# Row fetches shared by three engines, and VectorE in ScalarE's place

## The edit

SyncE and ScalarE each fetch half of the rows of the last 6 tiles (even positions) or 5 tiles (odd), so GpSimd fetches 122 or 123 tiles. The ids of those rows come as a second input, `row_ids`; VectorE clamps all of them ahead of the loop and turns them into byte offsets, which are stored in `byte_ids`. A group of register loads takes 32 offsets, where it took 16 ids. ScalarE's row fetches stand between its sigmoids. VectorE does ScalarE's copies, biases, gate scaling and inverse root (three Newton steps). Sigmoids now write into PSUM.

```diff
-SP_GROUP = 16
-SP_TILES = 2
+ROW_TILES = (6, 5)
+GROUP = 32
...
+NEWTON = 3
+ROOT_GUESS = 0x5F3759DF
...
     RING = 3
-    SP_TILE = TILES - SP_TILES
-    SP_GROUPS = SP_TILES * P // SP_GROUP
+    POOL_TILES = [TILES - n for n in ROW_TILES]
+    HALF = [n * P // 2 for n in ROW_TILES]
+    GROUPS = [n // GROUP for n in HALF]
...
@@ -67,7 +73,9 @@
 
 
         masked_emb = nc.dram_tensor("masked_emb", (V, D), F32, kind="Internal").ap()
-
+        table_bytes = masked_emb.bitcast(U8).rearrange("v b -> (v b)")
+        ROW = 4 * D
+        byte_ids = nc.dram_tensor("byte_ids", tuple(row_ids.shape), I32, kind="Internal").ap()
 
         rows = sb("rows", [P, 2, TILES, D])
...
@@ -234,36 +256,40 @@
                     const(w2[n * H1:(n + 1) * H1, n * H2:(n + 1) * H2], au_W2)
                 for n in range(8):
                     const(w3[n * H2:(n + 1) * H2, n:n + 1], au_W3)
+
+            sp.wait_ge(list_ready, 1)
+            sp.dma_start(byte_ids.rearrange("s n -> (s n)").rearrange("(p k) -> p k", p=P), id_list
+                         ).then_inc(list_stored, 16)
+            sp.wait_ge(list_stored, 16)
+            sp.dma_start(sp_ids[:, 0, :], byte_ids[0:1, 0:LIST_HALF]).then_inc(sp_ids_loaded[0], 16)
             sp.wait_ge(table_ready, 32)
-            with sp.Fori(0, S // 2) as i:
+            with nc.Fori(0, S // 2, engines=[mybir.EngineType.SP], hint_back_edge=True) as i:
                 for par in range(2):
                     s = 2 * i + par
 
+                    sp.dma_start(sp_ids[:, 1 - par, :], byte_ids[bass.ds(s + 1, 1), 0:LIST_HALF]
+                                 ).then_inc(sp_ids_loaded[1 - par], 16)
                     sp.wait_ge(ids_ready, s + 1)
                     sp.dma_start(ids_raw[:, par, :], ids[s + LOOKAHEAD]).then_inc(ids_loaded[par], 16)
-
-
-
-                    with nc.allow_non_contiguous_dma(reason="one id in a partition"):
-                        sp.dma_start(sp_ids[:, par, :], ids_ok[:, par, SP_TILE:TILES]
-                                     ).then_inc(sp_ids_ready[par], 16)
                     sp.wait_ge(rows_free, s + 1)
-                    sp.wait_ge(sp_ids_ready[par], 16 * i + 16)
+                    sp.wait_ge(sp_ids_loaded[par], 16 * i + 16)
                     sp.sem_inc(sp_begun, 1)
-                    for g in range(SP_GROUPS):
-                        _, row_ids = nc.values_load_multi_w_load_instructions(
-                            sp_ids[0:1, par, g * SP_GROUP:(g + 1) * SP_GROUP],
-                            engines=[mybir.EngineType.SP], min_val=0, max_val=V - 1,
+                    for g in range(GROUPS[par]):
+                        _, starts = nc.values_load_multi_w_load_instructions(
+                            sp_ids[0:1, par, g * GROUP:(g + 1) * GROUP],
+                            engines=[mybir.EngineType.SP], min_val=0, max_val=(V - 1) * ROW,
                             skip_runtime_bounds_check_because="VectorE clamps every id to the table")
-                        for n, row_id in enumerate(row_ids):
-                            lane, t = divmod(g * SP_GROUP + n, SP_TILES)
-                            sp.dma_start(rows[lane:lane + 1, par, SP_TILE + t, :],
-                                         masked_emb[bass.ds(row_id, 1), :]).then_inc(sp_gathered[par][g], 16)
+                        for n, start in enumerate(starts):
+                            lane, t = divmod(g * GROUP + n, ROW_TILES[par])
+                            sp.dma_start(rows[lane:lane + 1, par, POOL_TILES[par] + t, :].bitcast(U8),
+                                         table_bytes[bass.ds(start, ROW)].rearrange("(a b) -> a b", a=1)
+                                         ).then_inc(sp_gathered[par][g], 16)
             sp.wait_ge(result_ready, 1)
             sp.dma_start(out, result[:, :]).then_inc(stored, 16)
             sp.wait_ge(stored, 16)
...
@@ -280,7 +306,7 @@
                     pool.wait_ge(rows_free, 2 * i + par + 1)
                     pool.wait_ge(ids_ready, 2 * i + par + 1)
                     pool.sem_inc(gather_begun, 1)
-                    for t in range(SP_TILE):
+                    for t in range(POOL_TILES[par]):
                         pool.indirect_dma_start(rows[:, par, t, :], None, masked_emb,
                                                 bass.IndirectOffsetOnAxis(ids_ok[:, par, t:t + 1], 0)
                                                 ).then_inc(gathered[par][t // CHUNK_TILES], 16)
...
@@ -340,9 +366,11 @@
                     if c < CHUNKS - 1:
                         pe.wait_ge(gathered[par][c], (i + 1) * (16 * CHUNK_TILES))
                     else:
-                        pe.wait_ge(gathered[par][c], (i + 1) * (16 * (CHUNK_TILES - SP_TILES)))
+                        pe.wait_ge(gathered[par][c], (i + 1) * (16 * (CHUNK_TILES - ROW_TILES[par])))
                         for q in sp_gathered[par]:
-                            pe.wait_ge(q, (i + 1) * (16 * SP_GROUP))
+                            pe.wait_ge(q, (i + 1) * (16 * GROUP))
+                        for q in act_gathered[par]:
+                            pe.wait_ge(q, (i + 1) * (16 * GROUP))
                     if c >= 2:
                         pe.wait_ge(chunk_times_query, s * CHUNKS + c - 1)
...
@@ -432,60 +460,79 @@
                           emb[1:V, :].rearrange("(a b) d -> a (b d)", a=32)).then_inc(table_ready, 16)
             act.wait_ge(zero_ready, 1)
             act.dma_start(masked_emb[0:1, :], zero_row[:, :]).then_inc(table_ready, 16)
+            act.wait_ge(list_stored, 16)
             for c in range(CHUNKS):
                 act.wait_ge(query_turned, c + 1)
                 act.activation(queryT[:, c * COLS:(c + 1) * COLS], turned[:, c % 2, :], ACT.Copy
                                ).then_inc(queryT_ready, 1)
 
-            def step(i, par):
...
-            with act.Fori(0, S // 2) as i:
-                for par in range(2):
-                    step(i, par)
+            def sigmoid(n, s, w, z):
+
+
+                half = slice(w * WIDE, (w + 1) * WIDE)
+                act.activation((turned if w % 2 == 0 else z1_ps)[:, :, :].rearrange("p k c -> p (k c)"),
+                               z[:, half], ACT.Sigmoid, bias=shift[:, n:n + 1], scale=rstd[:, n:n + 1]
+                               ).then_inc(sigmoid_done[n], 1)
+
+            def sigmoids1_early(s):
+                act.wait_ge(shift_ready[0], s + 1)
+                sigmoid(0, s, 0, z1)
+                sigmoid(0, s, 1, z1)
+
+            def sigmoids1_late(s):
+                for w in (2, 3):
+                    act.wait_ge(h_ready[0], s * K1 + 2 * (w - 1))
+                    sigmoid(0, s, w, z1)
+
+            def sigmoids2(s):
+                act.wait_ge(shift_ready[1], s + 1)
+                sigmoid(1, s, 0, z2)
+                sigmoid(1, s, 1, z2)
+
+            def fetch_list(s, par, count):
+                act.wait_ge(rows_free, s + 1)
+                act.wait_ge(act_ids_loaded[par], 16 * count)
+                act.sem_inc(act_begun, 1)
+
+            def fetch(par, groups):
+                for g in groups:
+                    _, starts = nc.values_load_multi_w_load_instructions(
+                        act_ids[0:1, par, g * GROUP:(g + 1) * GROUP],
+                        engines=[mybir.EngineType.Activation], min_val=0, max_val=(V - 1) * ROW,
+                        skip_runtime_bounds_check_because="VectorE clamps every id to the table")
+                    for n, start in enumerate(starts):
+                        lane, t = divmod(HALF[par] + g * GROUP + n, ROW_TILES[par])
+                        act.dma_start(rows[lane:lane + 1, par, POOL_TILES[par] + t, :].bitcast(U8),
+                                      table_bytes[bass.ds(start, ROW)].rearrange("(a b) -> a b", a=1)
+                                      ).then_inc(act_gathered[par][g], 16)
+
+            def step(s, par, count, another):
+
+
+                if another:
+                    act.dma_start(act_ids[:, par, :], byte_ids[bass.ds(s + 2, 1), LIST_HALF:2 * LIST_HALF]
+                                  ).then_inc(act_ids_loaded[par], 16)
+                fetch_list(s + 1, 1 - par, count)
+                fetch(1 - par, range(0, 1))
+                sigmoids1_early(s)
+                fetch(1 - par, range(1, 2))
+                sigmoids1_late(s)
+                fetch(1 - par, range(2, 4))
+                sigmoids2(s)
+                fetch(1 - par, range(4, GROUPS[1 - par]))
+
+            for s in range(2):
+                act.dma_start(act_ids[:, s, :], byte_ids[s:s + 1, LIST_HALF:2 * LIST_HALF]
+                              ).then_inc(act_ids_loaded[s], 16)
+            act.wait_ge(table_ready, 32)
+            fetch_list(0, 0, 1)
+            fetch(0, range(GROUPS[0]))
+            with nc.Fori(0, S // 2 - 1, engines=[mybir.EngineType.Activation], hint_back_edge=True) as i:
+                step(2 * i, 0, i + 1, True)
+                step(2 * i + 1, 1, i + 2, True)
```

(109 more changed lines are left out.)

## The computation

```python
def dice(x, alpha):
    norm = (x - x.mean(axis=0)) / jnp.sqrt(x.var(axis=0, ddof=1) + EPS)
    p = jax.nn.sigmoid(norm)
    return alpha * x * (1.0 - p) + x * p
behaviors = x[:, :-1]
mask = (behaviors > 0).astype(jnp.float32)[..., None]
query = emb[x[:, -1]]
ub = emb[behaviors] * mask
q = jnp.broadcast_to(query[:, None, :], ub.shape)
feat = jnp.concatenate([q, ub, q - ub, q * ub], axis=-1)
h = dice(feat @ au_W1 + au_b1, au_a1)
h = dice(h @ au_W2 + au_b2, au_a2)
score = h @ au_W3 + au_b3
interest = (ub * score * mask).sum(axis=1)
comb = jnp.concatenate([interest, query], axis=-1)
m = jax.nn.relu(comb @ mlp_W1 + mlp_b1)
m = jax.nn.relu(m @ mlp_W2 + mlp_b2)
out = jax.nn.sigmoid((m @ mlp_W3 + mlp_b3)[:, 0])
```

## The kernel as it stood

| | |
|---|---|
| time, median of 3 | 31757.72 us (31753.56 to 31757.89) |
| the profiled execution's own time | 31754.68 us |
| its span | 31752.8 us |
| GpSimd (POOL) busy | 23897.9 us, 75% |
| TensorE (PE) busy | 15158.0 us, 48% |
| VectorE (DVE) busy | 10835.3 us, 34% |
| ScalarE (ACT) busy | 6887.0 us, 22% |
| DMA, mean | 28 GB/s |

### Profiler output for the unedited kernel

The page is one execution under the profiler, slowest core; times in us unless marked ns, Lnnn a source line. Parts: engine busy times, 40 slices in busy tenths (PEclk is TensorE's granted clock), DMA queues, the critical chain, the costliest instruction groups (busy, mean ns, idle before and its releaser), DMA issues.

```text
span 31752.8 us, 315438 instructions
## 1 busy us (share of the span) xinstructions
PE 15158.0 (48%) x37184; PEld 6131.5 (19%) x37184; DVE 10835.3 (34%) x18224; ACT 6887.0 (22%) x9166; POOL 23897.9 (75%) x25332
## 2 busy tenths in 40 slices
PE   4444444444444444444444444444444444444445
PEld 1111112111111111111111111111111111111112
DVE  2333333333333333333333333333333333333333
ACT  1222222222222222222222222222222222222222
POOL 7777777777777777777777777777777777777776
PEclk7666666666666666666666666666666666666666
DMA  2111111111111111111111111111111111111111
GB/s 60 28 28 28 28 28 28 28 28 28 27 28 28 28 28 28 28 28 28 28 28 28 28 28 28 28 28 28 28 28 27 28 28 28 28 28 28 27 28 23
DMA packets 976280, 896.86 MB, mean 28 GB/s; under 512 B 542626, under 2 KB 569122, under 8 KB 974370
## 3 DMA queue, kind: packets, MB, share of 16 engines
q0 software_dynamic: 810496, 831.57, 13.9%
q1 hardware_dynamic: 163856, 27.27, 0.5%
q10 hardware_dynamic: 418, 25.60, 0.2%
HBM read 882.32 MB, written 25.67 MB: 29 GB/s over the span
## 4 chain that ended last, share of the span: by engine, by line
POOL 75%; issue 25%; PE 0%; POOLq 0%; ACT 0%; DVE 0%; DMA 0%; DVEq 0%; ACTq 0%
POOL rows L284 75%; POOL interest L273 0%; PE score_ps L407 0%; PE stat_ps L400 0%; PE z_ps L392 0%; PE z_ps L394 0%; POOLq L278 0%; PE turned L296 0%; POOLq L282 0%; PE score_ps L379 0%; ACT turned L472 0%; PE z_ps L368 0%; POOLq L280 0%; DMA rows<-masked_emb,ids_ok 0%; PE z_ps L334 0%
## 5 line engine op out<-in xcount | busy, mean ns | idle before, releaser
L284 POOL DMA_INDIRECT rows<-masked_emb,ids_ok x25200 | 23776.8, 944 | 7683.8 <-issue 7683.8
L562 DVE TENSOR_TENSOR prodT<-turned,queryT 128x512 f32<-128x512 f32 x3200 | 2193.6, 691 | 16023.7 <-ACT featT L446 16023.7
L296 PE MATMUL turned<-ident,rows 128*128 128x128 f32 x12800 | 3044.4, 386 | 8985.3 <-DMA rows<-masked_emb,ids_ok 8847.8
L446 ACT ACTIVATE featT<-turned 128x512 f32<-128x512 f32 x3200 | 1900.2, 597 | 21529.5 <-PE turned L296 21528.4
L336 PE MATMUL z_ps<-prodT,wparts 128*64 128x512 f32 x6400 | 4505.7, 827 | 3601.1 <-DVE prodT L562 3601.1
L334 PE MATMUL z_ps<-featT,w_row 128*64 128x512 f32 x6400 | 5093.2, 929 | 56.8 <-ACT featT L446 56.8
L296 PEld LDWEIGHTS turned<-ident,rows 128*128 128x128 f32 x12800 | 2052.0, 196 | 12395.8 <-DMA rows<-masked_emb,ids_ok 10867.0
L624 DVE TENSOR_TENSOR z_ps<-rows,score_ps 128x512 f32<-128x512 f32 x3200 | 2207.2, 695 | 1128.7 <-ACT score_ps L483 1031.7
L336 PEld LDWEIGHTS z_ps<-prodT,wparts 128*64 128x64 f32 x6400 | 1203.6, 196 | 6677.4 <-DVE prodT L562 4025.6
L368 PE MATMUL z_ps<-gate,w 128*64 128x512 f32 x3200 | 1601.9, 980 | 1586.3 <-DVE gate L591 1086.0
L615 DVE TENSOR_TENSOR interest<-interest,z_ps 128x512 f32<-128x512 f32 x3200 | 2164.3, 682 | 0.0
(11 more groups left out here) (57 smaller groups left out, 4434.5 us busy)
## 6 DMA issues: line engine op xcount, KB each, us to landing
rows<-masked_emb SPq DMA_DIRECT2D x51200, 0.2 KB
rows<-masked_emb,ids_ok POOLq DMA_INDIRECT x25200, 2.4
masked_emb<-emb ACTq DMA_DIRECT2D x1, 25000.0 KB
ids_raw<-ids SPq DMA_DIRECT2D x202, 64.0 KB
sp_ids<-ids_ok SPq DMA_DIRECT2D x200, 1.0 KB
interest<-emb,query_ids POOLq DMA_INDIRECT x128
same<-same SPq DMA_DIRECT2D x2, 64.0 KB
b<-au_b SPq DMA_DIRECT2D x8, 0.1 KB
```

The lines of the kernel that those rows point to most:

```text
L284: pool.indirect_dma_start(rows[:, par, t, :], None, masked_emb, bass.IndirectOffsetOnAxis(ids_ok[:, par, t:t + 1], 0)).then_inc(gathered[p ...
L296: last = pe.transpose(turned[:, c % 2, r * P:(r + 1) * P], src[:, 2 * r:2 * r + 2, :].rearrange("p t d -> p (t d)"), ident[:, :])
L446: act.activation(featT[:, c % RING, :], turned[:, c % 2, :], ACT.Copy).then_inc(chunk_copied, 1)
L562: dve.tensor_tensor(prodT[:, c % RING, :], turned[:, c % 2, :], queryT[:, c * COLS:(c + 1) * COLS], ALU.mult).then_inc(chunk_times_query, 1)
```

## Forecast, written ahead of the run

GpSimd's indirect gathers were taken to bound the kernel: 24,500 x 1.248 us plus 292 us at the ends gives 30,880 us, and 20 us for VectorE's last step makes 30,900 us, expected between 30,830 and 31,600.

## Measured

Run time went down by 2.7%.

The changed kernel takes 30895.75 us (median of 4 runs, 30893.4 to 30897.68) against 31756.36 us before (median of 4): 860.6 us less, a ratio of 0.9729 (95% interval 0.9712 to 0.9746). The profiled execution spans 30891.6 us.

The account below looks back on a forecast made before the run.

Parts of the forecast that it names:

- GpSimd stays the bound: Whole loop: GpSimd's indirect gathers set the pace, 24,500 x 1.248 us plus 292 us at the two ends, 30,880 us.
- VectorE's extra work: Copies, gate arithmetic and a Newton root on VectorE, hidden inside each step; only the last step lengthens the end, 20 us.
- A row fetch will cost 0.36 to 0.40 us: Row queues: byte offsets remove the register operation, lists of 32 about halve the load share, from 0.492 us a row.
- Up to 0.41 us a row, ScalarE keeps up: ScalarE, per pair of steps: 704 rows and about 15 us of sigmoids must fit in GpSimd's 306 us.
- The strongest way to the other side: Row fetches stay at 0.492 us, ScalarE needs 361 us a pair, kernel about 36,400 us; slower had chance 0.19.

## Afterwards

### Why the prediction was right

The time fell because GpSimd, which sets the pace of every step before and after, has 700 fewer indirect gathers to issue out of 25,200. They cost 1.248 us each, 874 us by that price; the gathers' total fell by 864.7 us and the kernel by 860.6. The cause is isolated: with the changed kernel put back to 126 gathers a step, and everything else kept, it took 31760.24 us against 31757.76 us before.

- *GpSimd stays the bound: 24,500 gathers and 292 us at the two ends of the run give 30,880 us.* Right (30,879 with the unrounded price of a gather). The gathers took 30,595.9 us and the ends 295.7.
- *VectorE's extra work is hidden but for 20 us in the last step.* Hidden it is, at 50% busy. The 20 us were mis-sized: the two ends together grew by 3.5 us. The forecast of 30,900 us came so close partly because this term was too large while a gather came out 0.4 ns dearer, some 9 us in all.
- *A row fetch will cost 0.36 to 0.40 us.* Right in sum: 0.390 us on SyncE, and on ScalarE 73.38 us for 192 rows, 0.382. One of its two terms failed. Loading 32 values at once was to halve the share of a row in the register loads, 77 ns; it is 66 to 70 ns, as a load of 32 takes 2.12 to 2.24 us against 1.23 for 16. The register operation that byte offsets remove gave nearly all of the gain, with its gap: with the operation put back, a row on SyncE cost 0.478 us, 88 ns more.
- *Up to 0.41 us a row, ScalarE keeps up.* This limit was mis-sized. It counted issue and sigmoids only and left out that ScalarE waits in its own loop between a step's last row and that step's sigmoids. With one tile more fetched by rows in each pair of steps the kernel took 32999.23 us, though a row cost no more: in one step the last row landed 13.45 us after its issue, and ScalarE stood idle for 12 us before its first sigmoid. ScalarE's loop then took 327.4 us a pair. So the changed kernel's rows fit by an estimated 3 us in a pair of 306 us, and the limit was nearer 0.39 than 0.41 us a row. That ScalarE kept up at 0.382 us was in part luck, as the limit it was held against was too wide.
- *The strongest way to the other side: a row stays at 0.492 us, ScalarE needs 361 us a pair, and the kernel ends at 36,400 us.* The mechanism is real: with ids in place of offsets the kernel took 34691.0 us, slower than before, with SyncE issuing almost without a pause. There a row cost 0.478 us on SyncE, and SyncE, not ScalarE, set the pace of 344.5 us a pair. The change avoids it by dropping the address arithmetic.

The Trainium skill, "DMA: Bandwidth & Descriptors", section "Issuing engines are not separate DMA queues", says that transfers started by ScalarE, SyncE and GpSimd share the same 16 DMA engines, so that starting them from several engines saves only issue time. The trace agrees: what shrank is the time that GpSimd spends on issuing gathers, 31,460.6 to 30,595.9 us, and they land later now, in 3.4 us (median) against 2.4 before, and 2.4 with only two tiles a step fetched by rows.

### What to carry to other kernels

When one engine's issue of small transfers bounds a loop, take the gain to be the number of issues removed times their price, and then ask whether the engines that take them over can close their own loop in the shorter step. That loop is not the sum of their work: it includes the way from their last transfer through the other engines to the wait that they meet next. An idle stretch in a trace is slack only if what ends it doesn't itself wait for that engine's own work.

### What the runs showed of the hardware

A row fetch that needs a register operation costs more than the operation takes. On SyncE a row cost 0.390 us without one, 0.463 us with a plain one of 33 ns and 0.478 us with a fused one of 37 ns: 73 and 88 ns more. Loading registers costs 66 to 77 ns a value: 1.23 us for 16, 2.12 to 2.24 us for 32.

In the two kernels that load ids in place of byte offsets, where a row takes 0.44 to 0.48 us on each of two engines, ScalarE's last rows of a step landed about 2 us after their issue. With the rows of six tiles fetched this way at every position, and byte offsets, at 0.38 to 0.39 us a row, they landed after 12 to 13 us, and the row queues' share of the DMA engines' time rose from 0.5% to 4% each for 9% more rows. With only two tiles a step by rows, at the faster rate but in bursts of at most 128 rows on SyncE and 64 on ScalarE, the share stays at 0.3 to 0.4%. In the changed kernel it goes from 0.4% to 4% within some 60 us of both engines issuing together. A backlog fits all of this, but where in the DMA path the rows queue up isn't shown.
